# Mamba-2 and FP4 feed-forward block on one core: the 128-row state matmuls with zero blocks become 64-row and 64-column matmuls

**Profile.** One profiled execution on the slowest core, in us unless ns is written; L12 is line 12 of the kernel. 1 busy time (PEld: TensorE's weight loads), 2 busy tenths in 40 slices (PEclk: granted clock), 3 DMA queues, 4 the chain that ended last, 5 costly groups with the idle time before them and its releaser, 6 DMA issues.

```text
span 2662.1 us, 41967 instructions
## 1 busy us (share of the span) xinstructions
PE 2394.5 (90%) x13122; PEld 2048.4 (77%) x13122; DVE 2164.3 (81%) x3873; ACT 1222.4 (46%) x2356; POOL 1794.9 (67%) x1538
## 2 busy tenths in 40 slices
PE   0799999999999999999999999999999999999999
PEld 0688787877777778787777778778887778878777
DVE  7878888778888787878778978788888878887886
ACT  0544454544455544455444455434445444445443
POOL 1278666677766677666677766677666776766785
PEclk9999999999999999999999999999999999999999
DMA  2000000000000000000000000000000000000000
GB/s 82 5 21 1 20 20 20 20 18 3 20 20 20 20 16 4 20 20 20 20 8 12 20 20 20 20 8 12 20 20 20 20 4 16 20 20 20 20 1 21
DMA packets 44241, 47.27 MB, mean 18 GB/s; under 512 B 3820, under 2 KB 39408, under 8 KB 44144
## 3 DMA queue, kind: packets, MB, share of 16 engines
q1 hardware_dynamic: 42104, 45.82, 5.7%
q10 hardware_dynamic: 2040, 0.54, 0.1%
HBM read 21.19 MB, written 16.78 MB: 14 GB/s over the span
## 4 chain that ended last, share of the span: by engine, by line
DVE 37%; PE 35%; issue 18%; POOL 7%; DMA 1%; DVEq 1%; SPq 0%; ACT 0%; POOLq 0%; ACTq 0%
PE bank L654 10%; PE bank L535 6%; DVE both L1227 4%; DVE xv L1060 4%; DVE hv L1257 4%; DVE xv L1076 3%; DVE hs L1246 3%; DVE hv L1243 3%; PE bank L545 2%; PE bank L663 2%; POOL att L981 2%; POOL ce L986 2%; DVE u_in L1355 2%; POOL xv L903 2%; PE bank L587 1%
## 5 line engine op out<-in xcount | busy, mean ns | idle before, releaser
L1227 DVE SCALAR_TENSOR_TENSOR both<-xraw,cw,both 128x512 f32<-128x512 f32 x480 | 424.7, 956 | 40.8 <-issue 38.3
L654 PE MATMUL bank<-wdown_t,ht 128*128 128x256 f32 (+1 forms) x1536 | 381.8, 390 | 59.2 <-DVE u_in L1358 36.6
L654 PEld LDWEIGHTS bank<-wdown_t,ht 128*128 128x128 f32 (+1 forms) x1536 | 276.4, 189 | 153.2 <-issue 92.2
L545 PE MATMUL bank<-wgu_hi,xqt_hi 128*128 128x352 f32 x1024 | 344.0, 336 | 0.0
L545 PE MATMUL bank<-wgu_lo,xqt_hi 128*128 128x352 f32 x1024 | 334.1, 326 | 0.0
L545 PE MATMUL bank<-wgu_hi,xqt_lo 128*128 128x352 f32 x1024 | 333.9, 326 | 0.0
L786 ACT ACTIVATE he<-hv 128x704 bf16<-128x704 f32 x128 | 100.8, 787 | 439.3 <-POOL hv L941 439.3
L941 POOL TENSOR_TENSOR hv<-hv,hrs 128x704 f32<-128x704 f32 x128 | 177.7, 1388 | 165.0 <-DVE hrs L1253 161.2
L890 POOL TENSOR_TENSOR rstd<-ve,minus_half 128x4 f32<-128x4 f32 x32 | 32.5, 1015 | 351.9 <-DVE ve L1048 351.9
L852 ACT ACTIVATE ht<-bank 128x512 f32<-128x512 f32 (+2 forms) x384 | 116.4, 380 | 302.6 <-PE bank L644 302.6
L663 PE MATMUL bank<-wout_t,g 128*128 128x256 f32 x1024 | 252.6, 389 | 0.0
(11 more groups left out here) (182 smaller groups left out, 6312.7 us busy)
## 6 DMA issues: line engine op xcount, KB each, us to landing
u_in<-in_L_attn_u SPq DMA_DIRECT2D x32, 512.0 KB, 3.5
out<-u_in SPq DMA_DIRECT2D x32, 512.0 KB, 2.9
c<-both SPq DMA_DIRECT2D x64, 128.0 KB, 2.3
arena<-in_L_attn_in_proj_w SPq DMA_DIRECT2D x1, 1152.0 KB
hv<-in_L_ffn_w_down SPq DMA_DIRECT2D x1, 704.0 KB
arena<-in_L_ffn_w_gate SPq DMA_DIRECT2D x1, 640.0 KB
arena<-in_L_ffn_w_up SPq DMA_DIRECT2D x1, 640.0 KB
g<-in_L_attn_out_proj_w SPq DMA_DIRECT2D x1, 512.0 KB
```

Source lines behind the costliest of these rows:

```text
L545: mm = nc.tensor.matmul(banks[b][:, 0:FH], x[:, k, t * P:(t + 1) * P], wt[:, k, c0:c0 + FH], start=(n == 0), stop=(n == 3 * KT - 1))
L654: nc.tensor.matmul(banks[b][:, DIM:2 * DIM], ht[0:w, t % 2, k, :], wdown_t[0:w, k, :], start=(k == 0), stop=(k == FT - 1))
L1227: dve.scalar_tensor_tensor(out=xc[:, m, :], in0=xraw[:, m, j:j + BLOCK], scalar=cw[:, m, j:j + 1], in1=xc[:, m, :], op0=ALU.mult, op1=ALU. ...
```

**Old kernel.**

- median of 3 runs: 2662.87 us
- the profiled execution: time, span: 2663.89 us, 2662.1 us
- TensorE matmul busy: 2394.5 us, 90%
- TensorE weight load busy: 2048.4 us, 77%
- VectorE busy: 2164.3 us, 81%
- GpSimd busy: 1794.9 us, 67%
- ScalarE busy: 1222.4 us, 46%
- chain that ended last: VectorE 37%, TensorE 35%, issue 18%, GpSimd 7%
- mean granted clock: 0.984

**Reference program.**

```python
xn = _layernorm(x)
x = x + attn(xn) + ffn(xn)
# attn: in_proj, causal conv of 4 taps, silu, dt = softplus(...), then the scan:
att = scores[..., None] * decay * dt          # scores = C B^T, decay = exp(segment sums), causal
y_intra = einsum(att, x)                      # within a chunk
states = einsum(B, dt * decay_to_end, x)      # what a chunk adds to the state
new = carry * chunk_decay + states            # state passed on, chunk after chunk
y_inter = einsum(C, exp(cum), prev_states)    # what the state gives to y
y = y_intra + y_inter + D * x;  g = y * silu(z);  rms norm;  out_proj
# ffn: fp4(silu(fp4(xn) Wg) * (fp4(xn) Wu)) Wd
```

**Patch.**

`c2` and `ce` lose their zero blocks. In `scan_out` the state update comes first, as four matmuls of 64 columns of weights (128 rows, 128 moving columns), even heads to PSUM partitions 0 to 63 and odd heads to 64 to 127 of one bank. The state products follow as four matmuls of 64 rows: even heads use rows 0 to 63 and go to the bank `even`, odd heads rows 64 to 127 and the bank `odd`. The four `att` products of 128 x 128 come last. Each tile still takes two banks; the first half of each now holds `y` of two heads, and the second half of `even` the state update. VectorE reads `y` in two instructions in place of one and updates the state in one of 128 partitions in place of two of 64. GpSimd's `ce` has 256 columns in place of 512.

```diff
-        c2 = sb("c2", [P, 2, BLOCK])
+        c2 = sb("c2", [P, BLOCK])
-        ce = sb("ce", [P, 2, PAIRS, 2, P])
+        ce = sb("ce", [P, 2, PAIRS, P])
...
-            job("y", t)
-            job("state", t)
+            job("y", t, 0)
+            job("y", t, 1)
...
+            bank.read_by["y", t, 0] = (state_done, 0, t)
+            bank.read_by["y", t, 1] = (yd_done, 0, t)
...
                 def scan_out(t):
                     first = h == 0 and t == 0
-                    b = bank.of("y", t)
+                    even, odd = bank.of("y", t, 0), bank.of("y", t, 1)
+                    pe.wait_ge(*bw_done.at(at, t))
                     pe.wait_ge(*xdt_done.at(at, t))
-                    pe.wait_ge(*att_done.at(at, t))
-                    pe.wait_ge(*bank.emptied(at, "y", t))
+                    pe.wait_ge(*bank.emptied(at, "y", t, 0))
+                    for m in range(HEADS):
+                        nc.tensor.matmul(banks[even][m % 2 * STATE:(m % 2 + 1) * STATE, (PAIRS + m // 2) * P:(PAIRS + m // 2 + 1) * P],
+                                         bw[:, t % 2, m], xdt[:, t % 2, m], start=True, stop=True)
+                    pe.wait_ge(*bank.emptied(at, "y", t, 1))
                     if not first:
                         pe.wait_ge(*ce_done.at(at, t))
                         pe.wait_ge(*state_done.at(*((at, t - 1) if t else (at.plus(-1), TILES - 1))))
-                    for c in range(PAIRS):
-                        if not first:
-                            nc.tensor.matmul(banks[b][:, 2 * c * P:2 * (c + 1) * P], state[:, t % 2, c],
-                                             ce[:, t % 2, c].rearrange("p o i -> p (o i)"), start=True, stop=False)
-                        for m in range(2 * c, 2 * c + 2):
-                            mm = nc.tensor.matmul(banks[b][:, m * P:(m + 1) * P], xdt[:, t % 2, m], att[:, t % 2, m],
-                                                  start=first, stop=first or m % 2 == 1)
-                    mm.then_inc(bank.filled_sem[b], 1)
-                    b = bank.of("state", t)
-                    pe.wait_ge(*bw_done.at(at, t))
-                    pe.wait_ge(*bank.emptied(at, "state", t))
-                    for c in range(PAIRS):
-                        two = slice(2 * c, 2 * c + 2)
-                        mm = nc.tensor.matmul(banks[b][:, 2 * c * P:2 * (c + 1) * P],
-                                              bw[:, t % 2, two].rearrange("p o n -> p (o n)"),
-                                              xdt[:, t % 2, two].rearrange("p o i -> p (o i)"), start=True, stop=True)
-                    mm.then_inc(bank.filled_sem[b], 1)
+                        for m in range(HEADS):
+                            rows = slice(m % 2 * STATE, (m % 2 + 1) * STATE)
+                            nc.tensor.matmul(banks[odd if m % 2 else even][:, m // 2 * P:(m // 2 + 1) * P],
+                                             state[rows, t % 2, m // 2], ce[rows, t % 2, m // 2],
+                                             start=(m < 2), stop=False)
+                    pe.wait_ge(*att_done.at(at, t))
+                    for m in (0, 2, 1, 3):
+                        b = odd if m % 2 else even
+                        mm = nc.tensor.matmul(banks[b][:, m // 2 * P:(m // 2 + 1) * P], xdt[:, t % 2, m], att[:, t % 2, m],
+                                              start=first and m < 2, stop=(m >= 2))
+                        if m >= 2:
+                            mm.then_inc(bank.filled_sem[b], 1)
...
-                    pool.tensor_tensor(ce[:, t % 2], carry[:, t].unsqueeze(2).broadcast_to((P, PAIRS, 2, P)),
-                                       c2[:, :, t * P:(t + 1) * P].unsqueeze(1).broadcast_to((P, PAIRS, 2, P)),
+                    pool.tensor_tensor(ce[:, t % 2], carry[:, t],
+                                       c2[:, t * P:(t + 1) * P].unsqueeze(1).broadcast_to((P, PAIRS, P)),
                                        ALU.mult).then_inc(ce_done.sem, 1)
...
-                    dve.tensor_tensor(g[:, t % 2], banks[b][:, :].rearrange("p (h i) -> p h i", h=HEADS),
-                                      xd[:, :, t * P:(t + 1) * P], ALU.add).then_inc(yd_done.sem, 1)
+                    for o, b in ((0, even), (1, odd)):
+                        ins = dve.tensor_tensor(g[:, t % 2, o::2], banks[b][:, 0:PAIRS * P].rearrange("p (c i) -> p c i", c=PAIRS),
+                                                xd[:, o::2, t * P:(t + 1) * P], ALU.add)
+                    ins.then_inc(yd_done.sem, 1)
...
-                    for odd, rows in ((0, slice(0, STATE)), (1, slice(STATE, P))):
-                        if h == 0 and t == 0:
-                            ins = dve.tensor_copy(state[rows, (t + 1) % 2], psum[rows, :, odd])
-                        else:
-                            ins = dve.tensor_tensor(state[rows, (t + 1) % 2], psum[rows, :, odd], kept[rows], ALU.add)
+                    if h == 0 and t == 0:
+                        ins = dve.tensor_copy(state[:, (t + 1) % 2], psum)
+                    else:
+                        ins = dve.tensor_tensor(state[:, (t + 1) % 2], psum, kept[:, :, :], ALU.add)
```

More of the change, by code:

```diff
@@ L432, in build @@
             for name, by in (("seg", decay_done), ("cum", carry_done), ("xtok", xdt_done), ("score", bw_done),
-                             ("sumsq", rq_done), ("out", out_done), ("y", yd_done), ("state", state_done)):
+                             ("sumsq", rq_done), ("out", out_done)):
                 bank.read_by[name, t] = (by, 0, t)
+            bank.read_by["y", t, 0] = (state_done, 0, t)
+            bank.read_by["y", t, 1] = (yd_done, 0, t)
         def blocks(eng, body):
@@ L486, in body @@
                 sp.wait_ge(*bank.filled(at.plus(-1), "score", TILES - 1))
-                sp.dma_start(c2[0:STATE, 0, :], xc[STATE:P, XT - 1, :]).then_inc(c_moved.sem, 16)
-                sp.dma_start(c2[STATE:P, 1, :], xc[STATE:P, XT - 1, :]).then_inc(c_moved.sem, 16)
+                sp.dma_start(c2[0:STATE, :], xc[STATE:P, XT - 1, :]).then_inc(c_moved.sem, 16)
+                sp.dma_start(c2[STATE:P, :], xc[STATE:P, XT - 1, :]).then_inc(c_moved.sem, 16)
                 sp.wait_ge(*out_done.at(at))
@@ L606, in scan_in @@
                     nc.tensor.transpose(banks[b][:, 0:P], xc[:, XT - 1, cols], ident[:, :])
-                    nc.tensor.matmul(banks[b][:, P:2 * P], xc[0:STATE, XT - 1, cols], c2[0:STATE, 0, cols],
+                    nc.tensor.matmul(banks[b][:, P:2 * P], xc[0:STATE, XT - 1, cols], c2[0:STATE, cols],
                                      start=True, stop=True).then_inc(bank.filled_sem[b], 1)
@@ L869, in _ @@
                 pool.sem_inc(s.sem, s.credit)
-            pool.memset(c2[:, :, :], 0.0)
             pool.memset(raw_in[:, MT - 1], 0.0)
@@ L977, in body @@
                     if t < 2:
-                        pool.wait_ge(*bank.filled(at.plus(-1), "state", TILES - 2 + t))
+                        pool.wait_ge(*bank.filled(at.plus(-1), "y", TILES - 2 + t, 1))
                     else:
-                        pool.wait_ge(*bank.filled(at, "state", t - 2))
+                        pool.wait_ge(*bank.filled(at, "y", t - 2, 1))
                     pool.tensor_tensor(att[:, t % 2], decay[:, t], scm[:, t % 2].unsqueeze(1).broadcast_to((P, HEADS, P)),
@@ L1273, in scan_operands @@
                     if t < 2:
-                        dve.wait_ge(*bank.filled(at.plus(-1), "state", TILES - 2 + t))
+                        dve.wait_ge(*bank.filled(at.plus(-1), "y", TILES - 2 + t, 1))
                     else:
-                        dve.wait_ge(*bank.filled(at, "state", t - 2))
+                        dve.wait_ge(*bank.filled(at, "y", t - 2, 1))
                     dve.tensor_tensor(xdt[:, t % 2], banks[b][:, :].rearrange("p (h i) -> p h i", h=HEADS),
@@ L1302, in body @@
                         scan_operands(t + 1)
-                    b = bank.of("y", t)
-                    dve.wait_ge(*bank.filled(at, "y", t))
+                    even, odd = bank.of("y", t, 0), bank.of("y", t, 1)
+                    dve.wait_ge(*bank.filled(at, "y", t, 0))
+                    dve.wait_ge(*bank.filled(at, "y", t, 1))
                     dve.wait_ge(*xd_done.at(at))
@@ L1312, in body @@
                         dve.wait_ge(*gsq_done.at(at, t - 2))
-                    dve.tensor_tensor(g[:, t % 2], banks[b][:, :].rearrange("p (h i) -> p h i", h=HEADS),
-                                      xd[:, :, t * P:(t + 1) * P], ALU.add).then_inc(yd_done.sem, 1)
-                    b = bank.of("state", t)
-                    dve.wait_ge(*bank.filled(at, "state", t))
-                    psum = banks[b][:, :].rearrange("p (c o i) -> p c o i", c=PAIRS, o=2)
-                    dve.wait_ge(*kept_done.at(at, t))
-                    for odd, rows in ((0, slice(0, STATE)), (1, slice(STATE, P))):
-                        if h == 0 and t == 0:
```

(13 more changed lines are left out.)

**Forecast.** TensorE was taken as busiest, but also waiting for chains through VectorE and GpSimd; 0.9 + 0.3 + 0.2 us, 1.4 us per block, times 31 gave 43 us less, 2620 us, set to 2625 us; range 2575 to 2665 us.

**After the run.** The kernel now needs 2.4% less time.

The changed kernel takes 2598.88 us (median of 4 runs, 2597.45 to 2600.37) against 2662.14 us beside it: a ratio of 0.9761, 95% interval 0.9744 to 0.9778, or 63 us less. The profiled execution has a span of 2595.4 us and a mean granted clock of 0.987 (0.984 before).

What follows compares the result with a forecast made beforehand.

Steps and rivals of the forecast that it cites:

- what surely shrinks: GpSimd's ce, 1.95 us, by half; VectorE's state update, 0.85 to about 0.43 us; g, 0.68 us, becomes two of some 0.4 us.
- halving `ce` ends the wait of 0.9 us ahead of tile 3's scores: In tile 2 the chain att, ce, rg, u_in releases TensorE; halving ce ends 31 waits of about 0.9 us, 27.3 us.
- VectorE nets 0.3 us per block: VectorE's shorter state update, less the split g, shortens the wait ahead of the down product by 0.3 us per block.
- overlap takes eight passes to five: TensorE's products in different array halves overlap: eight passes of 0.11 us take five, in both groups, 0.65 us saved.
- changes of shape cost 0.3 to 0.5 us: TensorE's array changes shape two or three times more per tile, at about 0.1 to 0.2 us each.
- 0.2 us net is saved per tile: On TensorE, overlap less the changes of shape gains 0.2 us per tile.
- most of it is hidden at tiles 0, 1 and 3: Most of TensorE's 0.2 us per tile does not show at these tiles, where TensorE waits later anyway.
- The way to slower: No overlap, each shape change drains TensorE 0.4 us: 150 us in 128 tiles, some 90 us absorbable; 2720 us; slower 0.12.

**Why the prediction was right, and where it missed.**

The prediction was 2625 us, range 2575 to 2665 us, 83% for faster. The kernel took 2598.9 us: the direction and the range held, and the gain was 63 us where 37 us was forecast.

The main cause of the 63 us is GpSimd's halved `ce`. Put alone into the kernel before, with TensorE's instructions untouched, it took the time from 2662.4 to 2611.5 us, 51 us. Some 43 us of these are there when blocks of one kind are compared (1.36 to 1.40 us in each of 31 blocks); the rest is luck with the clock, as the trace had a stretch at half clock at the decay products in 4 of 15 second blocks of a sequence in place of 12, worth 1.4 us each. In the changed kernel, with `ce` put back to full width, the time was 2708.8 us, and 2668.2 us when unused matmuls kept TensorE's clock up: without the shorter `ce` no gain is left. The prediction named `ce` first among what surely shrinks.

**That halving `ce` ends the wait of 0.9 us ahead of tile 3's scores.** The mechanism was right and the term too large: of the block's 2.07 us, 0.53 us came here. `ce` beside VectorE's work fell from 1.95 us to 1.38 us, not by half, and a wait of 0.4 us stayed (10.2 us in total where it had been 27.3 us).

**That VectorE nets 0.3 us per block, from one state update in place of two and `g` in two parts.** This term was mis-sized most: TensorE's down product of tile 0 starts 1.02 us sooner. Two things make up nearly all of that. The two halves of `g` and the one state update, from start to the next start, take 0.99 us in place of 1.48 us. The other 0.50 us is an effect of `ce` on VectorE that the sum had left out: the normalisation of the next block shares the time with GpSimd's `att` and `ce`. The groups over the whole span, before and then changed (busy us, mean ns):

```profile
L1060 DVE TENSOR_SCALAR xv<-u_in,mv,rstd 128x256 f32<-128x256 f32 x128 | 107.3, 897 | 0.0
```

```profile
L1061 DVE TENSOR_SCALAR xv<-u_in,mv,rstd 128x256 f32<-128x256 f32 x128 | 91.5, 774 | 0.0
```

The same 128 instructions took 15.8 us less. With `ce` wide again in the changed kernel they took 108.2 us, and with the halved `ce` alone in the kernel before 90.6 us. A VectorE instruction of this kind that meets a running GpSimd instruction ends with it: one of 64 elements a partition took 0.87 us in place of 0.20 us when the state update was two instructions again and it started 0.46 us behind GpSimd's `g`. The Trainium skill says this in "SBUF — State Buffer", section "Who interferes with whom": `tensor_scalar` can use a port pair that VectorE and GpSimd hold for a whole instruction, one at a time. The rows agree with it, 0.87 us beside 0.20 us.

**That overlap takes eight passes to five, and that changes of shape cost 0.3 to 0.5 us, so that 0.2 us net is saved per tile.** The price of the changes was about right: in slots of 0.107 us (a 128-column record) the scan with its score product is 26 slots in 3.14 us before and 18 in 2.69 us after. That leaves 0.36 us for two changes of shape and 0.76 us for four, just under 0.2 us each. The overlap was under-sized: eight records take four slots, 0.86 us saved in both groups together and not 0.65 us, so the net is 0.45 us. The order of the heads does not matter (2598.1 us with 0, 2, 1, 3). The Trainium skill, "TensorEngine Tiling (Array Packing)", section "Key Properties", has both rules, that tiles run independently and that a change of mode drains the engine; the trace agrees with both, at the prices above.

**That most of it is hidden at tiles 0, 1 and 3.** Right. With all narrow matmuls in one half of the array, 0.86 us more in each of 128 tiles, which is 110 us of TensorE's time, the kernel lost 20 us (2619.1 us). TensorE is busy for 90% of the span, and of its scans little but tile 2's, 0.50 us per block, is on the path.

**The way to slower**, that nothing overlaps and each change drains for 0.4 us, did not happen. Two others exist that the prediction had not seen. One is the clock: with `ce` wide, the shorter scans let TensorE wait 2.0 us ahead of tile 2's down product, in place of 1.2 us before the change, and in 23 of 31 blocks it then worked at half the granted clock. That kernel took 2708.8 us; four more matmuls per block, whose results nobody reads, brought it to 2668.2 us.

The other is in the changed kernel itself and costs part of the gain. The queue that carries instructions moves 141 packets of 16 KB in place of 14. In 14 of the 15 second blocks of a sequence one of them falls into the store of the previous result, the store and the load of input behind it land about 1.6 us later, and VectorE's wait for this load grew from 19.8 to 44.4 us. The one such block with an early store took 76.8 us, the others 78.2 us: by this one block, an estimate of 20 us given back. No run tested it, but every trace with the narrow matmuls has this wait at 43 us or more, and the kernel before with the halved `ce` has it at 20.3 us.

The parts do not add up. Undone one at a time in the changed kernel, `ce` costs 110 us (41 us of it through the clock), the merged state update 24 us and the pairing 20 us, against a gain of 63 us in all. One reason is that each moves the time at which VectorE and GpSimd meet: the 64-element instruction `xs` took 8.0 us over the span before, 6.4 us in the changed kernel, but 29.2 us with the halved `ce` alone and 27.3 us with the state update in two. What was not tried is the merged state update alone in the kernel before, so its own share of the last 13 us, beside the pairing's, stays open. Both together are worth more than 13 us: the first blocks of a sequence, which the late load does not touch, went from 79.08 us with the halved `ce` alone to 78.12 us.

**What to carry to other kernels.**

Where several engines pass a block on to each other, follow the starts of one engine's groups through the block, before and after: they show which stretch got shorter, which busy shares do not. Count a shorter GpSimd instruction twice, once for itself and once for the VectorE instructions that it stood beside. Before making the busiest engine faster, see what it waits for next: a longer wait can cost its clock as well. When a change adds instructions, look at the instruction queue and at when stores and loads land.

**What the runs showed of the hardware.**

- Float32 matmuls of 64 rows, or of 64 columns of weights, in different halves of the array ran two at a time: 8 records in 4 slots of 0.11 us, with starts 7 ns apart, and 13 ns apart where the heads came in the order 0, 2, 1, 3. In one half they took 8 slots.
- Each change of the shape (128 x 128, 64 rows, 64 columns) cost TensorE just under 0.2 us.
- After a wait of 2.0 us TensorE's granted clock fell to half in 23 of 31 blocks; after waits of 0.9 us and 1.45 us at the same place it did not. Four matmuls that filled 0.86 us of it saved 41 us of 2709 us.
- Stretches at half clock are in every kernel here: after a wait of 1.8 us at the decay products in 12 of 31 blocks before the change and in 13 of the changed kernel. Before the change such a block took 1.4 us longer (80.28 against 78.86 us); in the changed kernel, where the late load holds the same blocks up, 78.24 against 78.22 us.
- A store of 512 KB landed at 5.6 us of a block, and at 6.8 to 7.4 us where a 16 KB packet of the instruction queue started between 3.6 and 5.2 us.
- A VectorE `tensor_scalar` of 64 elements a partition took 0.20 us, or 0.87 us where it started within a GpSimd instruction of 1.28 us, and ended with it. Four of 128 x 256 take 3.5 us beside a `ce` of 512 columns and 3.1 us beside one of 256.
